# The order max, max, score, score on TensorE inside a pair of heads, in a fused attention and feed-forward kernel

## The chip, the cores and the metric

The kernel runs on one core of one Trainium2 chip. The metric is the time of one execution on the device in microseconds (us), the median of several runs. Lower is better.

## The reference

One transformer block works on `x` of shape 2 x 1024 x 256 with a context memory of 77 rows. The memory is put ahead of keys and values, the tokens are masked causally, and the softmax takes off the largest score of each row before it exponentiates. A gelu feed-forward part with ternary weights follows.

```python
k = jnp.concatenate([mem_k, k], axis=2)
v = jnp.concatenate([mem_k, v], axis=2)
att = jnp.einsum('bhtd,bhsd->bhts', q, k) * (1.0 / np.sqrt(HEAD_DIM))   # 16 heads of 16
att = jnp.where(full_mask[None, None], att, -jnp.inf)                    # memory: all, tokens: causal
att = jax.nn.softmax(att, axis=-1)
y = jnp.einsum('bhts,bhsd->bhtd', att, v)
x = x + y_merged @ W_proj + b_proj
h = gelu(layernorm(x) @ ternary(W_fc).T)                                 # 256 -> 1024
x = x + layernorm(h, ln_w, ln_b) @ ternary(W_proj).T                     # 1024 -> 256
```

## The kernel before, in words

Each engine has a program of its own, written out by hand, and engines wait for each other's semaphores alone. No scheduler moves anything: what stands in a row in the code of an engine is what it runs in a row.

The attention works on 8 groups `g` of 4 heads (4 groups for each of the two batches). TensorE's function `slot(g)` runs through 14 steps. A step `s` is one block of 128 keys against up to 512 queries; `STEPS` holds its half `c` of the queries, its block and its width. The widths of steps 0 to 13 are 512, 205, 461, 333, 77 for the first 512 queries, and 512, 205, 512, 333, 512, 461, 512, 512, 77 for the others.

Two things run beside each other in a slot, one group apart:

- the scores of group `g`, with the keys on PSUM's partitions. For each pair of heads `k` two matmuls (line 1326, one for each head) fill `SC[k]`, two banks. ScalarE exponentiates them in one instruction (line 862) into `probs`. GpSimd clears what is masked on the diagonal (line 676). Two steps later `pv` multiplies `probs` with the values (line 1307; four matmuls, each of which the trace shows as two) into the bank `ACC`. There is one `SC[k]` for each pair, so a score of the next step waits for the exponential of this one (`pr_ready[k]`).
- the row maxima of group `g + 1`, which the next slot needs. They need the scores a second time, with the queries on the partitions. A unit is 128 queries against up to 512 keys, and each step takes one unit, four heads of it: `max_head` (line 1264) writes the scores of one head to one of three banks `MX`, and VectorE reduces that bank to one maximum for each row (line 1016, with a short instruction after it that reads the accumulator). The units' widths in steps 0 to 13 are 512, 205, 461, 77, 333, 512, 205, 512, 333, 512, 461, 512, 512, 77.

The three banks `MX` are used in turn, so `max_head` waits until VectorE has read the item three places earlier:

```python
def max_head(G, nu, h):
    qi, slot_, key, w = UNITS[nu]
    local = item(nu, h)
    bank_wait(G - 1, local)
    rows = slice(h % 2 * HALF, h % 2 * HALF + HALF)
    pe.matmul(MX[local % MXB][:, 0:w], stq[rows, G, h // 2, qi * P:(qi + 1) * P],
              stk[rows, G, h // 2, key:key + w], start=True, stop=True).then_inc(mx_full, 1)
```

All these matmuls contract over 64 rows of the array: even heads use rows 0 to 63, odd heads rows 64 to 127, so two of different halves can run at the same time. The score matmuls of a pair are issued odd head first (`for r in (1, 0)`). `pv` uses all 128 rows.

Below, the four maximum matmuls of a step are called M0 to M3, the two score pairs S0 and S1, the four multiplications by values PV, and VectorE's four maxima D0 to D3. Before the change a step on TensorE is M0, S0, M1, M2, S1, M3, PV. Steps 0 and 7 have one transpose more after PV (line 1272, `turn_rows`). It brings the finished maxima into rows, takes a place in the ring of the `MX` banks, is read by ScalarE (line 814) and placed by four DMAs (line 457) that S0 of step 5 and of the next slot's step 0 wait for (`mr_ld`). Slot 0 has no PV in its first two steps. Slot 7, the last one, has no maxima (`more` is false), and the first group's maxima are computed ahead of slot 0, between the projections.

Of the kernel before, what the change touches and what calls it, by code (L numbers as in the profile page):

```python
# [127 lines left out]
def item(nu, h):  # L128

    return HG * nu + h + sum(nu > at for at in ROWS_AT)  # L130
# [13 lines left out]
def build(nc, x, ctx_in, w_attn, b_attn, w_proj, b_proj, w_fc, ln_w, ln_b, w_out, out):  # L144
# [6 lines left out]
    with ExitStack() as es:  # L151
# [994 lines left out]
        def _(pe):  # L1146
# [78 lines left out]
            def fold_norm():  # L1225

                for which, rows in enumerate((fold, wT)):
                    pe.wait_ge(w2_ready, 3 + which)
                    pe.matmul(CC[:, which, :], ones[:, :], rows[:, 0, :], start=True, stop=True, skip_group_check=True)\
                        .then_inc(cc_full, 1)  # L1230
# [22 lines left out]
            def bank_wait(g, local):  # L1253
                signal, count = bank_free(g, local)
                if count > 0:
                    pe.wait_ge(signal, count)
# [10 lines that stand above are left out]
            def turn_rows(q, which, g):  # L1267

                local = rows_item(which)

                wait_apart(pe, bank_free(g, local), (mp_ready, q + 1))
                pe.transpose(MT[local % MXB], mparts[:, :, :, :, :].rearrange("p r h a i -> p (r h a i)"), identt[:, :])\
                    .then_inc(mx_full, 1)

            def project(n):
                if isinstance(n, int):
                    pe.wait_ge(late_ld, 48)
                pe.wait_ge(ynT_ready, n + 1)
                for tt in range(TT):
                    if not_first(n) and tt % 2 == 0:  # L1280
                        pe.wait_ge(gel_ready, HJ * n - 1 + tt // 2)
                    for k in range(KD):
                        ins = pe.matmul(FC[tt // 2][:, (tt % 2) * D:(tt % 2 + 1) * D], ynT[:, k, tt * P:(tt + 1) * P],
                                        wpr[:, k, :], start=(k == 0), stop=(k == KD - 1), skip_group_check=True)
                    if tt % 2 == 1:
                        ins.then_inc(pj_full, 1)

            def turn_norm(n, bank):
                for tt in range(TT):
                    pe.wait_ge(xn3, TT * n + tt + 1)  # L1290
                    for k in range(KD):
                        ins = pe.transpose(bank[:, k, tt * P:(tt + 1) * P], xn[:, tt, k * P:(k + 1) * P], ident[:, :])  # L1292
                ins.then_inc(ln_full, 1)

            def pv(g, s):
                c, j, col, tok, w = STEPS[s]
                rows = P if j < KB - 1 else LAST
                if j == 0:
                    pe.wait_ge(y_ready[1 - c], PRIME + g + c)
                for h in range(HG):  # L1300
                    if h % 2 == 0:
                        if DIAG[s] is None:
                            pe.wait_ge(pr_ready[h // 2], PRIME + NS * g + s + 1)
                        else:
                            done = sum(d is not None for d in DIAG[:s + 1])
                            pe.wait_ge(sel_ready[h // 2], NDIAG * g + done)
                    ins = pe.matmul(ACC[32 * h:32 * h + VD, col:col + w], vst[g // GB][0:rows, j, g % GB * HG + h, :],  # L1307
                                    probs[(NS * g + s) % PB][0:rows, h, 0:w], start=(j == 0),
                                    stop=(s == CEND[c]), skip_group_check=True)
                ins.then_inc(pv_done, 1)  # L1310

            def slot(g):
                more = g < NG - 1
                for s, (c, j, col, tok, w) in enumerate(STEPS):
                    rows = P if j < KB - 1 else LAST
                    if s == NS - 1 and not more:
                        turn_norm(0, LN0)
                    for k in range(2):
                        if more:
                            max_head(g + 1, s, 2 * k)  # L1320
                        pe.wait_ge(pr_ready[k], PRIME + NS * g + s)
                        if j == 0 and k == 0:
                            pe.wait_ge(mr_ld, 16 * HG * (CB * g + c + 1))
                        for r in (1, 0):
                            of = slice(r * HALF, r * HALF + HALF)
                            ins = pe.matmul(SC[k][0:rows, r, 0:w], stk[of, g, k, j * P:j * P + rows],  # L1326
                                            stq[of, g, k, tok:tok + w], start=True, stop=True)
                        ins.then_inc(sc_full[k], 1)
                        if more:
                            max_head(g + 1, s, 2 * k + 1)  # L1330
                    if NS * g + s >= LAG:
                        pv(*divmod(NS * g + s - LAG, NS))
                    if s == ROWS_AT[0]:
                        turn_rows(CB * g + 1, 0, g)
                    if s == PROJECT_AT and not more:
                        fold_norm()
                        project(0)
                    if s == ROWS_AT[1] and more:
                        turn_rows(CB * g + 2, 1, g)
# [38 lines left out]
            for g in range(NG):  # L1378
                slot(g)
# [75 lines left out]
```

## Time and profile before

| | |
|---|---|
| median of 3 runs | 464.43 us (461.55 to 465.14) |
| time of the profiled execution | 461.56 us |
| its span, first to last instruction | 459.8 us |
| mean granted TensorE clock | 0.984 |
| slots 0 to 6, with maxima | 92.8 us to 304.2 us |
| slot 7 | 304.2 us to about 338 us |
| busy in the whole span | PE 86%, VectorE (DVE) 73%, ScalarE (ACT) 59%, GpSimd (POOL) 41% |

The profiled execution is 2.9 us under the median of the runs; outside of its span lie 1.8 us. The page divides the span into 40 slices of 11.5 us; the slots with maxima are slices 9 to 26. An engine whose slices show 9 there is busy nearly all the time, but whether it sets the pace is told by what it and the others wait for.

### The profile page before, as it was taken

The numbers are of one execution on the slowest core, as the hardware profiler recorded it, in microseconds if no ns is written. First come the engines' busy times: TensorE is split into PE (matmuls) and PEld (weight loads), VectorE is DVE, ScalarE is ACT, GpSimd is POOL, SyncE is SP. The second block draws the span as 40 slices with busy tenths as digits, with TensorE's granted clock in tenths as the row PEclk, the third lists the DMA queues.
The fourth block names the chain that finished last, engine by engine and source line by source line (L and its number), as shares of the span: only waits on it lengthen the run. The fifth ranks groups of instructions, "written<-read, shape, count | busy, mean of one in ns | idle before, by whom it ended". The sixth has DMA issues, their size and how long they took to land.

```text
span 459.8 us, 8391 instructions
## 1 busy us (share of the span) xinstructions
PE 396.2 (86%) x2538; PEld 173.3 (38%) x2538; DVE 336.0 (73%) x1130; ACT 269.2 (59%) x383; POOL 186.6 (41%) x280
## 2 busy tenths in 40 slices
PE   1796899979989989999898998886789898998975
PEld 0352544522222222222222222212337656766564
DVE  5647286879999999999998999940429478386371
ACT  2464433478788787898888878887573050140310
POOL 6642996034261362532314123132446183172430
PEclk9999899989999999999999999999999999898999
DMA  8454232200000000000100000005514123000001
GB/s 271 150 187 141 51 113 76 88 3 24 1 26 24 25 25 1 26 26 1 48 3 25 26 1 31 29 24 150 140 38 131 37 63 97 23 23 23 23 1 46
DMA packets 23627, 25.76 MB, mean 56 GB/s; under 512 B 5114, under 2 KB 18785, under 8 KB 23458
## 3 DMA queue, kind: packets, MB, share of 16 engines
q1 hardware_dynamic: 22736, 25.01, 17.1%
q8 instruction: 18, 0.29, 0.3%
q10 hardware_dynamic: 850, 0.27, 0.2%
q14 instruction: 23, 0.19, 0.1%
HBM read 12.05 MB, written 6.42 MB: 40 GB/s over the span
## 4 chain that ended last, share of the span: by engine, by line
PE 52%; DVE 17%; issue 14%; POOL 7%; ACT 5%; DMA 3%; SPq 1%; DVEq 0%; POOLq 0%; ACTq 0%
PE ps L1264 16%; PE ps L1307 11%; DVE junk L1016 11%; PE ps L1405 7%; PE ps L1180 5%; PE ps L1195 4%; PE ps L1326 4%; PE ps L1394 3%; DVE mpart L1016 3%; DMA stq<-r_scr 2%; POOL stq L711 2%; POOL probs L701 2%; POOL stq L651 2%; ACT probs L862 1%; DMA ctx_t<-in_ctx 1%
## 5 line engine op out<-in xcount | busy, mean ns | idle before, releaser
L1016 DVE CUSTOM_DVE_ANT_0 junk<-ps,window 128x512 bf16<-128x512 f32 (+3 forms) x448 | 219.8, 544 | 23.5 <-PE ps L1264 20.8
L862 ACT ACTIVATE probs<-ps,scales 128x1024 f32<-128x1024 f32 (+4 forms) x224 | 186.3, 883 | 47.4 <-PE ps L1326 46.3
L1264 PE MATMUL ps<-stk,stq 64*128 64x512 f16 (+3 forms) x448 | 118.7, 330 | 24.4 <-DVE mpart L1016 17.9
L676 POOL TENSOR_SCALAR_AFFINE_SELECT probs<-probs 128x256 f32<-128x256 f32 (+3 forms) x160 | 58.3, 369 | 151.6 <-ACT probs L862 150.1
L1326 PE MATMUL ps<-stq,stk 64*128 64x512 f16 (+4 forms) x448 | 97.1, 327 | 7.2 <-ACT probs L862 6.9
L1264 PEld LDWEIGHTS ps<-stk,stq 64*128 64x128 f16 x448 | 35.1, 93 | 154.7 <-DVE mpart L1016 142.6
L1307 PE MATMUL ps<-probs,vst 128*17 128x512 f32 (+5 forms) x896 | 92.6, 486 | 0.2
L1405 PE MATMUL ps<-w,stk 128*128 128x257 f32 x256 | 60.8, 397 | 4.4 <-DVE stk L1116 3.4
L1405 PEld LDWEIGHTS ps<-w,stk 128*128 128x128 f32 x256 | 50.5, 199 | 13.5 <-DVE stk L1116 4.2
L880 ACT ACTIVATE stk<-ps 128x512 f32<-128x512 f32 x32 | 19.0, 596 | 32.9 <-PE ps L1394 32.9
L1016 DVE DVE_READ_ACCUMULATOR2_ANT mpart<- 128x1 f32 x448 | 37.1, 83 | 0.0
L1180 PE MATMUL ps<-xkT,wqk 128*128 128x512 f32 x64 | 33.6, 655 | 2.2 <-ACT xkT L743 2.1
L1326 PEld LDWEIGHTS ps<-stq,stk 64*128 64x128 f16 x448 | 24.9, 96 | 20.9 <-ACT probs L862 17.9
L1097 DVE TENSOR_REDUCE stk<-probs 128x512 f32<-128x2048 f32 x8 | 29.7, 3752 | 3.8 <-POOL probs L701 3.8
L1394 PE MATMUL ps<-vst,fcT 128*128 128x512 f16 x128 | 28.5, 379 | 0.8 <-ACT stk L880 0.8
L964 DVE SCALAR_TENSOR_TENSOR parts<-ps,bqk,parts 128x512 f16<-128x512 f32 x16 | 12.0, 750 | 18.8 <-ACT parts L749 18.8
L842 ACT ACTIVATE vst<-ps 128x512 f16<-128x512 f32 x8 | 4.3, 594 | 36.2 <-PE ps L1292 36.2
L696 POOL TENSOR_TENSOR rs_h<-ve_h,nhalf 128x2 f32<-128x2 f32 x8 | 5.6, 702 | 44.4 <-DVE ve_h L1114 44.4
L1307 PEld LDWEIGHTS ps<-probs,vst 128*17 128x17 f32 (+1 forms) x896 | 15.1, 95 | 21.3 <-issue 17.2
L749 ACT ACTIVATE parts<-ps,bqk 128x512 f16<-128x512 f32 x16 | 10.9, 684 | 19.5 <-PE ps L1180 19.4
L1107 DVE COPY moments<-ps 128x4 f32<-128x4 f32 x8 | 1.3, 158 | 26.7 <-PE ps L1413 26.7
L701 POOL TENSOR_TENSOR probs<-stk 128x512 f32<-128x512 f32 x16 | 19.2, 1230 | 3.1 <-ACT stk L880 3.1
(133 smaller groups left out, 366.9 us busy)
## 6 DMA issues: line engine op xcount, KB each, us to landing
y_scr<-ystage SPq DMA_DIRECT2D x16, 256.0 KB, 2.0
x_a<-in_x SPq DMA_DIRECT2D x6, 512.0 KB, 6.3
stq<-parts SPq DMA_DIRECT2D x24, 128.0 KB, 2.1
stk<-parts SPq DMA_DIRECT2D x24, 128.0 KB, 2.1
stq<-y_scr SPq DMA_DIRECT2D x8, 256.0 KB
stq<-r_scr SPq DMA_DIRECT2D x8, 256.0 KB
out<-stk SPq DMA_DIRECT2D x8, 256.0 KB, 2.1
wT<-in_x SPq DMA_DIRECT2D x2, 512.0 KB, 5.4
```

The lines of the kernel that those rows point to most:

```text
L676: pool.affine_select(out=part, in_=part, compare_op=ALU.is_ge, fill=0.0, base=tok + a + MEM - P * j, pattern=[[0, 2], [1, dw]], channel_mu ...
L701: pool.tensor_tensor(sq[0][:, j, :], gel[j], gel[j], ALU.mult).then_inc(sq_ready[0], 1)
L862: act.activation(probs[(NS * g + s) % PB][0:rows, 2 * k:2 * k + 2, 0:w], SC[k][0:rows, :, 0:w], ACT.Exp, scale=scales[0:rows, 3:4]).then_i ...
L880: act.activation(gel[j], FC[j % 2], ACT.Gelu).then_inc(gel_ready, 1)
L1016: dve.tensor_tensor_reduce(junk[local % MXB][:, 0:w], MX[local % MXB][:, 0:w], window[:, start:start + w], 1.0 / SHIFT, LOWEST, ALU.add, A ...
L1097: dve.tensor_reduce(halves[half][:, :], sq[half][:, :, :].rearrange("p j t -> p t j"), AX.X, ALU.add).then_inc(ssq_ready, 1)
L1180: ins = pe.matmul(QK[m % 2], wqk[:, k, m, :], xkT[:, k, first:first + CH], start=(k == 0), stop=(k == KD - 1))
L1264: pe.matmul(MX[local % MXB][:, 0:w], stq[rows, G, h // 2, qi * P:(qi + 1) * P], stk[rows, G, h // 2, key:key + w], start=True, stop=True). ...
L1307: ins = pe.matmul(ACC[32 * h:32 * h + VD, col:col + w], vst[g // GB][0:rows, j, g % GB * HG + h, :], probs[(NS * g + s) % PB][0:rows, h, 0 ...
L1326: ins = pe.matmul(SC[k][0:rows, r, 0:w], stk[of, g, k, j * P:j * P + rows], stq[of, g, k, tok:tok + w], start=True, stop=True)
L1394: ins = pe.matmul(FC[j % 2], fcT[:, k, j, :], part[:, k, :], start=(k == 0 and part is hi), stop=(k == KD - 1 and part is lo))
L1405: pe.matmul(FO[:, tt % 2, 0:D + 1], gel[j][:, tt * P:(tt + 1) * P], w2[:, j, 0:D + 1], start=(j == 0), stop=(j == HJ - 1), skip_group_chec ...
```

## The change

M1 moves ahead of S0, and M3 moves ahead of S1. Nothing is added and nothing removed, and every matmul keeps its operands, its bank and its waits. A step on TensorE is now M0, M1, S0, M2, M3, S1, PV. The change is under `if more`, so slot 7 stays as it was.

```diff
                     for k in range(2):
                         if more:
                             max_head(g + 1, s, 2 * k)
+                            max_head(g + 1, s, 2 * k + 1)
                         pe.wait_ge(pr_ready[k], PRIME + NS * g + s)
                         if j == 0 and k == 0:
                             pe.wait_ge(mr_ld, 16 * HG * (CB * g + c + 1))
@@
                             ins = pe.matmul(SC[k][0:rows, r, 0:w], stk[of, g, k, j * P:j * P + rows],
                                             stq[of, g, k, tok:tok + w], start=True, stop=True)
                         ins.then_inc(sc_full[k], 1)
-                        if more:
-                            max_head(g + 1, s, 2 * k + 1)
                     if NS * g + s >= LAG:
                         pv(*divmod(NS * g + s - LAG, NS))
```

TensorE's program at step 11 of slot 2, to the first matmul of step 12. `ps` is PSUM, 1264 are the M, 1326 the scores, 1307 is PV; `x2` are two alike in a row. Before:

```order
L1264 MATMUL ps<-stk,stq 128x512 [waits mx_read]
L1326 MATMUL ps<-stq,stk 128x512 [waits pr_ready0]
L1326 MATMUL ps<-stq,stk 128x512
L1264 MATMUL ps<-stk,stq 128x512 [waits mx_read] x2
L1326 MATMUL ps<-stq,stk 128x512 [waits pr_ready1]
L1326 MATMUL ps<-stq,stk 128x512
L1264 MATMUL ps<-stk,stq 128x512 [waits mx_read]
L1307 MATMUL ps<-probs1,vst0 17x512 [waits pr_ready0]
```

The same place of TensorE's program after the change (the scores have line 1327 there):

```order
L1264 MATMUL ps<-stk,stq 128x512 [waits mx_read] x2
L1327 MATMUL ps<-stq,stk 128x512 [waits pr_ready0]
L1327 MATMUL ps<-stq,stk 128x512
L1264 MATMUL ps<-stk,stq 128x512 [waits mx_read] x2
L1327 MATMUL ps<-stq,stk 128x512 [waits pr_ready1]
L1327 MATMUL ps<-stq,stk 128x512
L1307 MATMUL ps<-probs1,vst0 17x512 [waits pr_ready0]
```

The last M of the step, whose bank is free only when VectorE has read D0 of the same step, stood right ahead of PV and has the pair S1 between itself and PV now.

TensorE's program in step 1 of slot 2, right after the transpose of `turn_rows`. Before:

```order
L1272 MATMUL ps<-identt,mparts 32x128 [waits mp_ready,mx_read,const_ready]
L1264 MATMUL ps<-stk,stq 128x205 [waits mx_read]
L1326 MATMUL ps<-stq,stk 128x205 [waits pr_ready0]
L1326 MATMUL ps<-stq,stk 128x205
L1264 MATMUL ps<-stk,stq 128x205 [waits mx_read]
L1264 MATMUL ps<-stk,stq 128x205 [waits mt_read]
```

And after:

```order
L1272 MATMUL ps<-identt,mparts 32x128 [waits mp_ready,mx_read,const_ready]
L1264 MATMUL ps<-stk,stq 128x205 [waits mx_read] x2
L1327 MATMUL ps<-stq,stk 128x205 [waits pr_ready0]
L1327 MATMUL ps<-stq,stk 128x205
L1264 MATMUL ps<-stk,stq 128x205 [waits mt_read]
```

S0 stands behind the bank of M1 now, that is behind D3 of the step before. The programs of the four other engines are the same instructions in the same order.

## Rows read from the trace of the kernel before

**Rows 1.** The page: busy tenths of VectorE and granted TensorE clock in 40 slices.

```profile
DVE  5647286879999999999998999940429478386371
PEclk9999899989999999999999999999999999898999
```

**Rows 2.** Windows, one slot each: us, busy time of each engine (instructions), clock, DMA.

```profile
153.77:183.71 29.94, 27.30 (x231) 7.22 (x228) 27.86 (x114) 24.71 (x32) 12.29 (x28) 1.00 0.05 19
...
273.52:304.15 30.63, 27.25 (x230) 7.21 (x226) 28.55 (x115) 24.72 (x32) 8.16 (x25) 1.00 0.07 23
```

**Rows 3.** Waits in slot 2 (153.77 to 183.71): us in total, times, longest.

```profile
PEld ps L1264 <- DVE mpart L1016: 19.2, 39, 0.9
```

**Rows 4.** Timeline of TensorE, step 11 of slot 2: start us, us, what.

```profile
176.70 0.39 PE L1264 MATMUL ps<-stk,stq 64*128 64x512 f16 x1
176.70 0.60 PE L1326 MATMUL ps<-stq,stk 64*128 64x512 f16 x2
176.93 0.85 PE L1264 MATMUL ps<-stk,stq 64*128 64x512 f16 x2
177.40 0.60 PE L1326 MATMUL ps<-stq,stk 64*128 64x512 f16 x2
178.00 0.39 PE L1264 MATMUL ps<-stk,stq 64*128 64x512 f16 x1
178.32 1.05 PE L1307 MATMUL ps<-probs,vst 128*17 128x512 f32 x8
179.31 0.39 PE L1264 MATMUL ps<-stk,stq 64*128 64x512 f16 x1
```

**Rows 5.** Timeline of VectorE, D0 of steps 11 and 12 of slot 2.

```profile
177.25 0.69 DVE L1016 CUSTOM_DVE_ANT_0 junk<-ps,window 128x512 bf16<-128x512 f32 x1
...
179.84 0.69 DVE L1016 CUSTOM_DVE_ANT_0 junk<-ps,window 128x512 bf16<-128x512 f32 x1
```

**Rows 6.** Timeline of TensorE, M0 of steps 1, 6, 13; M1, M2 and S1 of step 1.

```profile
156.40 0.26 PE L1264 MATMUL ps<-stk,stq 64*128 64x205 f16 x1
...
156.90 0.26 PE L1264 MATMUL ps<-stk,stq 64*128 64x205 f16 x2
156.99 0.25 PE L1326 MATMUL ps<-stq,stk 64*128 64x205 f16 x2
...
165.97 0.26 PE L1264 MATMUL ps<-stk,stq 64*128 64x205 f16 x1
...
181.81 0.20 PE L1264 MATMUL ps<-stk,stq 64*128 64x77 f16 x1
```

**Rows 7.** Timeline of VectorE, D0 of steps 1, 6 and 13.

```profile
156.81 0.38 DVE L1016 CUSTOM_DVE_ANT_0 junk<-ps,window 128x205 bf16<-128x205 f32 x1
...
166.66 0.37 DVE L1016 CUSTOM_DVE_ANT_0 junk<-ps,window 128x205 bf16<-128x205 f32 x1
...
182.29 0.24 DVE L1016 CUSTOM_DVE_ANT_0 junk<-ps,window 128x77 bf16<-128x77 f32 x1
```

**Rows 8.** Timeline of TensorE, slot 0: M0 of its step 1.

```profile
95.31 0.26 PE L1264 MATMUL ps<-stk,stq 64*128 64x205 f16 x1 [0.35 <-DVE mpart L1016]
```

**Rows 9.** The exponentials of step 2 (ScalarE), their second mask (GpSimd), their PV (TensorE).

```profile
158.34 1.95 ACT L862 ACTIVATE probs<-ps,scales 128x922 f32<-128x922 f32 x2
...
160.42 0.41 POOL L676 TENSOR_SCALAR_AFFINE_SELECT probs<-probs 128x256 f32<-128x256 f32 x1 [0.51 <-ACT probs L862]
...
162.77 0.97 PE L1307 MATMUL ps<-probs,vst 128*17 128x461 f32 x8
```

**Rows 10.** The page: the weight loads of M, busy us, mean ns.

```profile
L1264 PEld LDWEIGHTS ps<-stk,stq 64*128 64x128 f16 x448 | 35.1, 93 | 154.7 <-DVE mpart L1016 142.6
```

**Rows 11.** Windows: step 2 of slot 0, and step 2 of slot 2.

```profile
96.77:100.35 3.58, 3.58 (x16) 0.73 (x17) 2.84 (x12) 2.11 (x3) 1.30 (x4) 0.53 0.02 5
157.74:160.24 2.50, 2.43 (x21) 0.54 (x18) 2.50 (x11) 2.50 (x4) 1.01 (x3) 1.00 0.27 106
```

## The prediction

> **What bounds the kernel now.** I read the page's slices first [rows 1]. VectorE is at 9 through the slots with maxima and the TensorE clock is at full speed there but for one slice, so only these seven slots matter; the change touches nothing else. The windows [rows 2] then say how full each engine is in a slot of 29.94 us: VectorE 27.86, TensorE 27.30, ScalarE 24.71. VectorE looks like the bound, yet it is idle for 2.1 us in each slot, and the slots repeat to a hundredth. The waits [rows 3] show the reason. TensorE (its weight loads, which carry the wait) waits for VectorE 39 times in a slot, 19.2 us in total. A loop in which TensorE waits for VectorE, and VectorE in turn is idle at times, is a chain that passes through both.
>
> The timeline gives that chain [rows 4, 5]. Step 11 of slot 2 starts with M0 at 176.70. D0 follows at 177.25 (0.55 later: M0 has to run and VectorE to see it). M3 needs the bank of D0 and starts at 178.00 (0.75: D0 and the read of its accumulator). PV follows M3 at 178.32 (0.32), and the next M0 follows PV at 179.31 (0.99). The four legs are 2.61 us, which is the step. D0 of the next step comes 2.59 us after D0 of this one. VectorE's own work in a step of width 512 is four times 0.61, or 2.44 us (a long instruction of 0.69 us overlaps the next by 0.08), so it has only 0.15 us to spare, and TensorE's leg from M3 through PV to the next M0 is what no one hides. S0 and S1 are not on the chain. Before the change S1 starts at 177.40, in the 0.6 us in which TensorE waits for D0 anyway.
>
> **What the change does to that chain.** M3 still starts when D0 has been read. But S1 now stands between M3 and PV, so the third leg grows by S1. TensorE starts in order, and S1 begins with the odd head, whose rows M3 occupies; the even head then runs beside it. So the pair costs one passage of its columns, not two. Its price for 512 columns is the distance of two matmuls on the same rows: M0 and S0 start at 176.70, the next pair at 176.93 [rows 4], 0.22 to 0.23 us. For 205 columns the same distance is 0.09 (156.90 to 156.99) [rows 6], in proportion. So the pair costs 0.22 in the six steps of width 512, 0.20 in the two of 461, 0.14 in the two of 333, 0.09 in the two of 205 and 0.03 in the two of 77: 1.32 + 0.40 + 0.28 + 0.18 + 0.06 = 2.24 us a slot.
>
> What gives some of it back is VectorE, in steps where D0 starts late because VectorE is still at the step before. Unhindered, D0 follows an M0 of width 512 by 0.53 (179.31 to 179.84) [rows 4, 5] and one of 205 by 0.41 (156.40 to 156.81) [rows 6, 7], so one of 77 by some 0.36. In step 6 it takes 0.69 (165.97 to 166.66) and in step 13 0.48 (181.81 to 182.29). If TensorE gets to these steps 0.22 us later with VectorE's work unchanged, D0 starts 0.22 and 0.12 us sooner after M0. Step 11 gives 0.02. That is 0.36 back, and 2.24 - 0.36 = 1.88 us more for each slot.
>
> The other movements I cost at nothing, for these reasons. **M1 ahead of S0**: M1 takes the place that the first score had beside M0, and S0 starts 0.22 later with both heads at once, when its second head started before, so the exponential starts as before. In steps 1 and 8 (after the transpose) M1 waits for D3 of the step before, so S0 goes from 156.40 to about 157.0 and its exponential 0.4 to 0.5 us later; steps 1 to 4 get 0.45 us longer in the same time, which covers the save of `ACC` and the DMAs queued behind it on SP too. **S1 after M3**: S1 starts M0 + 0.55 + 0.75 + 0.22 = 1.52 us into a step of 512 where it was 0.70, so its exponential comes 0.8 us late. Who waits for it? PV, but two steps on. The tightest case is step 2: the exponentials end at 160.29, the mask at 160.83, and PV starts at 162.77 [rows 9], 1.9 us of cover against 0.8. The pair S1 of the next step needs the bank too, but it has moved by the same amount, and ScalarE has 24.71 us of work in what are now 31.8. If this cover were gone, the price would be that of the second rival. **M2 ahead of nothing new**: it waits for D3 of the step before, as now.
>
> **Slot 0** has no PV in steps 0 and 1, and there TensorE itself waits for VectorE before the next M0 (0.35 us idle ahead of step 1) [rows 8], which hides S1. So it pays 1.88 - 0.22 - 0.09, or 1.57. Slot 6 has the same four legs in all but step 8, where VectorE inverts denominators (30.63 in place of 29.94) [rows 2]; I take the 1.88. **The sum** is 6 x 1.88 + 1.57 = 12.8 us. On the profiled execution's own time, 461.56, that is 474.4; its span would go from 459.8 to 472.6. The median of the runs was 464.43, 2.9 above the profiled one, and a new median should stand to that: 464.43 + 12.8 = 477.2. I forecast 477.
>
> **Both ends of S1's price.** It can't be under 0, and it would be 0 if PV could begin beside it or VectorE were the only bound. Above, a weight load of its own may stand in the open. Here a rule of the Trainium skill can be weighed. The rows of M0, S0 and M1 show 0.22 to 0.23 us from one matmul to the next on the same 64 rows [rows 4], and 512 columns at 2.4 GHz are 0.213, so no load shows between them. The page "TensorE: Matmul & The Clock Gate", Part 3, says that a weight load overlaps running matmuls only when the row group differs. M3 and the odd head of S1 share their rows; by that rule each S1 would show its load too, and the sum would be some 9 us more. The measured distance decides, and I take 0.22.
>
> **The rivals.**
> VectorE hides it (chance 0.07): 27.86 of 29.94 busy could mean that VectorE paces most steps and S1 fills TensorE's idle time. The 39 waits speak for it. Against it, PV and the next M0 follow M3 with no gap in step 11, and the 0.15 us to spare there is less than the 0.22 added. It would give 464 to 468.
> Late scores become the bound (0.06): S1's exponential is 0.8 us late, and in the short steps 1 to 4 and 8 that lateness could reach PV or the next S0. One stall of 0.5 us in each of two places in each slot is 7 us, 484. The 1.9 us of cover is against it.
> A load shows ahead of S1 (0.04): if M3's passage didn't hide the load of S1, 98 loads (14 steps, 7 slots) of 0.093 us [rows 10] would come on top, 9 us, 486 in all. The 0.22 of [rows 4] speaks against it.
> The clock falls (0.05): step 2 of slot 0 ran with a granted clock of 0.53, after two steps in which TensorE was less busy for want of PV, and took 3.58 us against 2.50 [rows 11]. A slot stretched to 31.8 us has TensorE 6% less busy; if one step in each slot fell so, 7 x 1.1 = 8 us come on top, 485. A shift of the one low stretch moves the total by 1 us at most, either way.
> Faster (0.03): M1 and M3 earlier keep VectorE fed. Its idle time in the narrow steps would close, and if S1 ran wholly beside M3's other rows and PV, nothing would be paid for it. That is at most VectorE's idle time, 2.1 us a slot [rows 2]; a third of it in seven slots is 4.9 us, 459.5. It decides for a gain only where D1 or D3 waits for a matmul that stood behind scores. M3 starts by D0's read at 178.00 both before and after, so it is not such a one.
>
> **How the numbers follow.** My forecast has a chance of 0.75, with a range of its own from 471 (the low base of 461.56, and a quarter less) to 481. The range of 470 to 484 adds half of the two dearer rivals. A difference under 1% (4.6 us) can't be told from no change here. Faster by over 1%: 0.03. Within 1%: 0.07. Slower by over 1%: 0.90.
>
> **What the profile after would show.** Right: slots 1 to 5 take 31.8 us, within 0.2; in a step of 512 M3 stays 0.75 after D0, S1 starts 0.22 after M3, PV 0.54 after M3, and the step takes 2.83 in place of 2.61; VectorE's busy time in a slot stays at 27.9 and its idle time grows by 1.9; M0's distance to D0 in step 6 falls from 0.69 to about 0.47; slot 7 and all behind it unchanged. Wrong: PV still 0.32 after M3 (S1 ran beside), PV waiting for `probs` (late scores), S1 over 0.3 after M3 (a load), or low clock in the slots.

## The result

The changed kernel takes 476.65 us, the median of 4 runs (474.78 to 480.89). Before it is 464.78 us, the median of 4 runs (461.55 to 466.56). The ratio is 1.028, with a 95% interval of 1.018 to 1.037. The prediction was 477. The profiled execution took 475.42 us, with a span of 473.7 us, 13.9 more than before.

### The profile page after: what moved, and what is told of

Its sections match the earlier page's. It is cut to its first block, busy times and chain, and to the rows that moved or that the text cites. A ratio compares the mean times of both kernels' runs of the same rounds, so it can differ in the third digit from the quotient of the medians.

```text
span 473.7 us, 8391 instructions
## 1 busy us (share of the span) xinstructions
PE 393.0 (83%) x2538; PEld 171.3 (36%) x2538; DVE 337.0 (71%) x1130; ACT 273.9 (58%) x383; POOL 185.8 (39%) x280
## 4 chain that ended last, share of the span: by engine, by line
PE 57%; issue 14%; DVE 13%; POOL 7%; ACT 5%; DMA 3%; SPq 1%; DVEq 0%; POOLq 0%; ACTq 0%
PE ps L1264 15%; PE ps L1307 13%; DVE junk L1016 7%; PE ps L1404 7%; PE ps L1327 6%; PE ps L1180 5%; PE ps L1195 4%; PE ps L1393 3%; DVE mpart L1016 2%; DMA stq<-r_scr 2%; POOL stq L711 2%; POOL probs L701 2%; POOL stq L651 1%; ACT probs L862 1%; PE ps L1283 1%
## 5 line engine op out<-in xcount | busy, mean ns | idle before, releaser
L862 ACT ACTIVATE probs<-ps,scales 128x1024 f32<-128x1024 f32 (+4 forms) x224 | 192.4, 884 | 56.8 <-PE ps L1327 56.7
L1264 PE MATMUL ps<-stk,stq 64*128 64x512 f16 (+3 forms) x448 | 111.5, 331 | 43.9 <-DVE mpart L1016 41.1
L1327 PE MATMUL ps<-stq,stk 64*128 64x512 f16 (+4 forms) x448 | 91.2, 328 | 5.7 <-ACT probs L862 5.4
L1264 PEld LDWEIGHTS ps<-stk,stq 64*128 64x128 f16 x448 | 32.8, 93 | 161.5 <-DVE mpart L1016 149.0
L1097 DVE TENSOR_REDUCE stk<-probs 128x512 f32<-128x2048 f32 x8 | 29.7, 3749 | 3.8 <-POOL probs L701 3.8
L1327 PEld LDWEIGHTS ps<-stq,stk 64*128 64x128 f16 x448 | 22.8, 96 | 16.1 <-ACT probs L862 14.7
L1307 PEld LDWEIGHTS ps<-probs,vst 128*17 128x17 f32 (+1 forms) x896 | 15.1, 95 | 34.8 <-issue 26.6
```

What stands on the lines that cost most here:

```text
L862: act.activation(probs[(NS * g + s) % PB][0:rows, 2 * k:2 * k + 2, 0:w], SC[k][0:rows, :, 0:w], ACT.Exp, scale=scales[0:rows, 3:4]).then_i ...
L1097: dve.tensor_reduce(halves[half][:, :], sq[half][:, :, :].rearrange("p j t -> p t j"), AX.X, ALU.add).then_inc(ssq_ready, 1)
```

## The profile after

The page's two lines that answer to [rows 1]: busy tenths of VectorE and granted TensorE clock.

```profile
DVE  5646477879889898898898898960328758387272
PEclk9999999979999999999999999999899999898999
```

VectorE's row of nines is broken by eights. The clock has one lower slice in slot 0, as before, and a new one in slot 7.

The windows of the eight slots and of what lies behind them (columns as in [rows 2]; the first line is slot 0):

```profile
92.50:125.38 32.88, 27.77 (x210) 6.64 (x210) 28.04 (x114) 24.90 (x31) 11.62 (x26) 0.90 0.03 10
...
157.16:188.94 31.78, 26.38 (x232) 6.79 (x228) 28.01 (x114) 25.39 (x32) 12.20 (x28) 1.00 0.05 19
...
284.29:316.54 32.25, 26.38 (x230) 6.78 (x227) 28.72 (x115) 25.45 (x32) 8.06 (x25) 1.00 0.06 22
316.54:352.34 35.80, 27.38 (x216) 10.46 (x213) 7.33 (x18) 24.75 (x35) 10.82 (x24) 0.95 0.35 104
352.34:473.70 121.36, 106.47 (x492) 76.64 (x492) 73.67 (x119) 31.55 (x56) 50.08 (x38) 0.97 0.15 47
```

The same stretches before, where they are not among [rows 2]: slot 0, slot 7 and the rest.

```profile
92.80:123.83 31.03, 27.35 (x210) 7.36 (x211) 27.81 (x114) 24.26 (x31) 11.76 (x26) 0.95 0.03 11
304.15:338.46 34.31, 25.70 (x217) 9.29 (x213) 7.33 (x18) 24.78 (x35) 10.84 (x24) 1.00 0.40 109
338.46:459.80 121.34, 106.48 (x492) 76.67 (x492) 73.69 (x119) 31.56 (x56) 50.11 (x38) 0.97 0.16 47
```

Slots 1 to 5 take 31.78 us each where they took 29.94, so 1.84 more. VectorE's busy time in slot 2 is 28.01 in place of 27.86, nearly the same; its idle time has grown from 2.1 to 3.8. Slot 0 adds 1.85, slot 6 adds 1.62. That is 1.85 + 5 x 1.84 + 1.62 = 12.7 us in the seven slots. Slot 7 adds 1.5, the rest nothing, and slot 0 starts 0.3 earlier: 13.9, the difference of the spans.

TensorE and VectorE in step 11 of slot 2, which answers to [rows 4] and [rows 5]:

```profile
181.59 0.39 PE L1264 MATMUL ps<-stk,stq 64*128 64x512 f16 x2
181.81 0.38 PE L1327 MATMUL ps<-stq,stk 64*128 64x512 f16 x2
182.08 0.39 PE L1264 MATMUL ps<-stk,stq 64*128 64x512 f16 x1
182.88 0.39 PE L1264 MATMUL ps<-stk,stq 64*128 64x512 f16 x1 [0.41 <-DVE mpart L1016]
182.88 0.60 PE L1327 MATMUL ps<-stq,stk 64*128 64x512 f16 x2
183.41 1.05 PE L1307 MATMUL ps<-probs,vst 128*17 128x512 f32 x8
184.40 0.39 PE L1264 MATMUL ps<-stk,stq 64*128 64x512 f16 x2
```

```profile
182.12 0.69 DVE L1016 CUSTOM_DVE_ANT_0 junk<-ps,window 128x512 bf16<-128x512 f32 x1
...
184.57 0.08 DVE L1016 DVE_READ_ACCUMULATOR2_ANT mpart<- 128x1 f32 x1
184.93 0.69 DVE L1016 CUSTOM_DVE_ANT_0 junk<-ps,window 128x512 bf16<-128x512 f32 x1 [0.28 <-PE ps L1264]
```

| leg in step 11 | before | after |
|---|---|---|
| M0 to D0 | 0.55 | 0.53 |
| D0 to M3 | 0.75 | 0.76 |
| M3 to PV | 0.32 | 0.53 |
| PV to the next M0 | 0.99 | 0.99 |
| the step | 2.61 | 2.81 |

M3 starts at 182.88, when VectorE has read D0. The row of S1 begins with it: one of its two matmuls starts at 182.88 beside M3 and, as its 0.60 us against 0.39 for one show, the other a passage of 0.21 behind it. PV starts 0.53 after M3. VectorE has finished D3 by 184.65 and waits 0.28 us for the first matmul of the next step, where the same gap was 0.06 us before (179.78 to 179.84).

## The experiments

Every number for a slot below is of one profiled execution and is read as above. Where the runs' own medians differ by less than 1%, the slots decide: where the clock stays up, slots 1 to 5 of one execution repeat within 0.02 us, but for one slot that is 0.07 to 0.10 us longer in three of the last kernels.

**Each half of the change alone.**

```diff
-                            max_head(g + 1, s, 2 * k + 1)
+                            if k == 0:                       # first_pair; k == 1 in second_pair
+                                max_head(g + 1, s, 2 * k + 1)
...
+                        if more and k == 1:                  # first_pair; k == 0 in second_pair
+                            max_head(g + 1, s, 2 * k + 1)
```

> Only the first pair is in the new order: M0, M1, S0, M2, S1, M3, PV. My theory (the chain): the change costs what S1 adds between M3 and PV, so this half costs nothing. A slot takes 29.95 to 30.0 us (29.94 before), PV follows M3 by 0.32 us as before, and the time is that of before within 0.3%. The rival that two maxima in a row, or S0 behind the bank of M1, is what costs: half or all of the 1.84 us a slot, 30.9 to 31.8 us, the time up by 6 to 13 us.

> Only the second pair is in the new order: M0, S0, M1, M2, M3, S1, PV. The chain theory: all of the cost, a slot of 31.8 us, PV 0.53 us after M3 in a step of 512, the time up by 12 to 13 us (2.8%). The rival that S0 behind M1 costs: half of it or nothing, 29.9 to 30.9 us a slot.

Slot 2 of the kernel with only the first pair changed, then of the one with only the second pair changed:

```profile
154.62:184.58 29.96, 27.36 (x230) 7.61 (x227) 27.86 (x114) 24.61 (x32) 12.27 (x28) 1.00 0.05 19
```

```profile
157.33:189.10 31.77, 26.41 (x231) 6.77 (x228) 28.01 (x114) 25.42 (x32) 12.20 (x28) 1.00 0.05 19
```

The first half costs 0.02 us a slot, the second 1.83. The medians say the same of the cost: 462.37 us with a ratio of 0.995 (0.991 to 0.999) for the first pair, and 475.41 us with 1.024 (1.015 to 1.032) for the second. The 0.5% by which the first looks faster is not in its slots, and nothing here explains it. In the first kernel S0 of step 1 starts 0.50 us after M0, behind the bank of M1, as the prediction had described; its lateness costs nothing. The rival that M1's wait ahead of S0 matters is out.

**Maxima two and two, scores out of the way.**

```diff
+                    for what in "01ab23P":       # digits: M; a, b: S0, S1; P: PV
+                        if what in "0123":
+                            if more:
+                                max_head(g + 1, s, int(what))
+                        elif what in "ab":
+                            scores("ab".index(what))
+                        elif NS * g + s >= LAG:
+                            pv(*divmod(NS * g + s - LAG, NS))
```

> Maxima stay two and two together, but both score pairs stand ahead of M2: M0, M1, S0, S1, M2, M3, PV. Nothing but maxima stands between D0's release of M3 and PV. The chain theory: PV follows M3 by 0.32 us, a slot takes 29.9 to 30.0 us, the time is that of before within 0.5%, with S1 as early as it can be. If two maxima in a row ahead of PV cost something by themselves (a drain, a load), the slot is over 30.5 us.

Slot 2 took 29.97 us and the median was 463.83 (ratio 0.999, 0.995 to 1.003). Maxima in a row ahead of PV cost nothing. So neither the new neighbourhood of M2 and M3 nor a load between them is the cause; S1's place is.

**What was added to the leg, doubled.** The order is `"0123abP"`.

> Both score pairs stand between M3 and PV: M0, M1, M2, M3, S0, S1, PV. What the change put into the leg from M3 to PV is doubled. The chain theory: PV follows M3 by 0.75 us in a step of 512 (0.32, and twice 0.22), the step takes 3.05 us, and a slot 34.1 to 34.8 us, twice the 1.84 us added or some more, since both exponentials now start late and ScalarE has its two in a row after them; span up by 29 to 34 us. If a fixed cost for maxima in a row were the cause (a drain, a load), the slot would stay near 31.8 to 32.5 us.

TensorE in step 11 of slot 2 of this kernel:

```profile
204.97 0.39 PE L1264 MATMUL ps<-stk,stq 64*128 64x512 f16 x1 [0.60 <-DVE mpart L1016]
204.98 0.81 PE L1324 MATMUL ps<-stq,stk 64*128 64x512 f16 x4
205.72 1.05 PE L1307 MATMUL ps<-probs,vst 128*17 128x512 f32 x8
206.71 0.39 PE L1264 MATMUL ps<-stk,stq 64*128 64x512 f16 x2
```

PV follows M3 by 0.75: 0.32, 0.53 and 0.75 with no, one and two pairs between. The step takes 3.03. That part came as expected. The whole did not: 532.2 us in one run, 67 more than before where 29 to 34 were expected, and an undisturbed slot of 35.40 where 34.1 to 34.8 were. Its windows, two in slot 2 and then the undisturbed slot 5:

```profile
167.70:173.95 6.25, 4.35 (x42) 1.53 (x40) 4.73 (x19) 3.84 (x6) 1.68 (x6) 1.00 0.00 0
173.95:201.30 27.35, 24.40 (x129) 4.57 (x125) 15.07 (x63) 13.88 (x18) 8.59 (x16) 0.50 0.06 21
...
300.09:335.49 35.40, 26.82 (x232) 7.55 (x228) 28.24 (x114) 24.36 (x32) 8.09 (x25) 1.00 0.05 17
```

In slots 2 to 4 the granted clock fell to half, 1.2 GHz, for 27 us each; TensorE was busy 4.35 of the 6.25 us ahead of the fall in slot 2, which are steps 0, 1 and half of step 2. A slot so disturbed takes 44 us, and slot 1, with two low stretches of 3.4 us, took 38.3. TensorE's busy time ahead of the fall does not tell why: the first 5.95 us of slot 2 and of slot 5, in which no fall came, are alike.

```profile
167.70:173.65 5.95, 4.19 (x40) 1.42 (x36) 4.43 (x17) 3.56 (x6) 1.38 (x6) 1.00 0.00 0
300.09:306.04 5.95, 4.20 (x40) 1.42 (x36) 4.43 (x17) 3.56 (x6) 1.38 (x6) 1.00 0.00 0
```

Slot 5, without a fall, takes 35.40 us, 5.46 more than before. Of these twice 1.84 is 3.7; the other 1.8 us come mainly in narrow steps: step 1 takes 1.82 us in place of 1.34, step 6 1.84 in place of 1.57 and step 13 2.32 in place of 1.90. Both exponentials now start late there (ScalarE waits 11.0 us for scores in slot 5, against 5.1 in slot 2 before).

**S1 behind PV.** The order is `"01a23Pb"`.

> S1 stands behind PV: M0, M1, S0, M2, M3, PV, S1. PV follows M3 by 0.32 us again, but the next M0 has S1 ahead of it. If the whole chain M3, PV, next M0 counts, and not the place between M3 and PV, the slot takes at least the 31.8 us of the change (S1 adds its 0.22 to the leg from PV to M0 in its place). The rival of late scores sees S1 another 1.0 to 1.2 us later than in the change: if lateness of the scores costs anything, it shows here as more than 31.8 us, by my reckoning up to 33, in the narrow steps 1, 3, 4 and 13, where the next S0 or S1 would wait for ScalarE. If only the place between M3 and PV counted, it would be 29.9 us.

TensorE in step 11 of slot 2, and the windows of the slot, of its step 1 and its step 2:

```profile
194.21 0.38 PE L1264 MATMUL ps<-stk,stq 64*128 64x512 f16 x2
...
195.49 0.39 PE L1264 MATMUL ps<-stk,stq 64*128 64x512 f16 x1 [0.41 <-DVE mpart L1016]
195.80 1.05 PE L1307 MATMUL ps<-probs,vst 128*17 128x512 f32 x8
196.79 0.39 PE L1324 MATMUL ps<-stq,stk 64*128 64x512 f16 x2
197.02 0.38 PE L1264 MATMUL ps<-stk,stq 64*128 64x512 f16 x2
```

```profile
167.37:201.58 34.21, 28.44 (x232) 7.56 (x231) 28.15 (x114) 24.46 (x32) 11.98 (x27) 0.95 0.05 17
...
170.44:172.26 1.82, 0.95 (x17) 0.49 (x17) 0.81 (x5) 1.71 (x3) 0.28 (x1) 1.00 0.00 0
...
172.26:176.02 3.76, 3.50 (x18) 0.59 (x18) 2.83 (x12) 2.01 (x3) 1.23 (x3) 0.69 0.19 71
```

PV is back at 0.31 after M3, and the next M0 comes 1.22 after PV in place of 0.99. The step takes 2.81 us, to the hundredth that of the change. So what counts is the whole way from M3 to the next M0, not the place between M3 and PV. The slot is longer than in the change, 34.21 us (499.61 us in one run): step 1 takes 1.82 with ScalarE busy for 1.71 of it and TensorE for 0.95. What TensorE waits for there is the bank of the transpose:

```profile
171.71 0.26 PE L1264 MATMUL ps<-stk,stq 64*128 64x205 f16 x2 [0.87 <-ACT mrows L814]
```

ScalarE reads that bank (line 814) only behind the late exponential of step 0, and M2 needs the bank. So late scores cost time here, by way of a maximum and not of PV. The kernel with both pairs behind M3 has the same wait of 0.87 us in step 1 of its slot 5. In each of slots 1 to 5 the clock falls in step 2 (in slot 2 0.69 on average, 3.76 us against 2.50 before). The slot was expected at 33 us at most. Two of the three dearer rivals of the prediction, late scores and the clock, are thus real mechanisms of this kernel. In slots 1 to 6 of the change neither shows; at which delay of S1 they begin was not measured.

**The finding turned round.** If what lies from M3 to the next M0 sets the pace, PV itself should go ahead of the last maxima where the step before leaves VectorE idle.

```diff
+ORDER = {4: "0a12P3b", NS - 1: "0a1P23b"}
+                    for what in ORDER.get(s, "0a12b3P"):
```

> The order of before in 12 steps. In step 4 it is M0, S0, M1, M2, PV, M3, S1, and in step 13 M0, S0, M1, PV, M2, M3, S1. There PV is long (461 and 512 columns) and stood between the last maxima and the next step, in which VectorE waited 1.0 and 0.5 us for its first. The chain theory, turned to use: with PV taken off the leg from M3 to the next M0, and S1 back on it only where it has 77 columns (0.03 us), step 4 falls from 2.17 to about 1.5 us and step 13 from 1.90 to about 1.25, step 5 and step 0 give back 0.2 of it, and a slot takes 28.8 us. Seven slots gain 7.5 us: a span of 452, 1.6% under before. The rival that VectorE paces the slots (27.9 of 29.94 us busy) would leave 29.9; late masks or scores would show as PV waiting, up to 30.5.

The median was 461.42 us, ratio 0.996 (0.993 to 1.000), and a slot took 29.81 us, not 28.8. Step 4 fell to 1.45 as expected, but step 5 rose from 2.30 to 2.75, and step 13 rose to 2.03. The timelines at the end of slot 2 of this kernel, TensorE's and then VectorE's, say why:

```profile
183.14 0.21 PE L1265 MATMUL ps<-stk,stq 64*128 64x77 f16 x2
183.18 0.21 PE L1325 MATMUL ps<-stq,stk 64*77 64x77 f16 x2
183.99 0.39 PE L1265 MATMUL ps<-stk,stq 64*128 64x512 f16 x1 [0.60 <-DVE mpart L1017]
```

```profile
183.69 0.24 DVE L1017 CUSTOM_DVE_ANT_0 junk<-ps,window 128x77 bf16<-128x77 f32 x1
183.85 0.08 DVE L1017 DVE_READ_ACCUMULATOR2_ANT mpart<- 128x1 f32 x1
183.97 0.20 DVE L1029 TENSOR_REDUCE negm<-mpart 128x16 f32<-128x48 f32 x1
```

The last scores are issued at 183.18, but M0 of the next slot waits until D3 is read at 183.93. A slot has 58 items for three banks and starts again with the first bank, which is the one that D3 used. With PV last, that wait was hidden. And after steps 4 and 13 VectorE has the reduction of 0.20 us (line 1029), which the reckoning had left out: in step 5 M0 came early and D0 0.99 us after it. Two kernels, step_4_only and five_steps, test that reading; seven_steps was planned before it.

> PV early in step 4 alone: M0, S0, M1, M2, PV, M3, S1; step 13 as before. In the kernel with both steps changed, step 13 took 2.03 us in place of 1.90, with M0 of the next slot waiting 0.6 us for D3: the ring of the three MX banks starts anew in each slot of 58 items, so the first M0 of a slot takes the bank that D3 has just read. If that is why the step lost, leaving it as before gives 0.13 us a slot back: 29.7 us (29.81 with both), step 4 about 1.45 and step 5 about 2.75. If step 4's gain was also due to step 13, the slot is back at 29.9.

> As the kernel with PV early in steps 4 and 13, and also PV ahead of the last maxima in steps 2, 3, 6, 8 and ahead of M3 in step 12. By the same reckoning a slot takes 28.6 us, 0.2 less again, which is near VectorE's own 27.9. It risks more: PV comes sooner after its exponentials, by up to 1 us of the 1.9 us of cover in step 2. If that cover is used up, a slot takes over 29 us, and it is no better than the kernel with two steps changed.

> Orders chosen with the ring's restart taken into account. Step 4: M0, M1, M2, PV, M3, S0, S1. Step 6: M0, M1, PV, S0, M2, M3, S1. Step 11: M0, S0, M1, S1, M2, PV, M3. Step 12: M0, PV, M1, M2, S0, S1, M3. Step 13: PV, M0, M1, M2, M3, S0, S1. The others as before. By the chain, with D3 of step 13 now early and its scores, of 77 columns, last, a slot takes 29.0 us: steps 11 and 12 together 5.2 (5.1 before), step 13 1.35 in place of 1.90, step 4 1.5 in place of 2.17, step 5 2.7. Seven slots gain 6.4 us, a span of 453.5. If the scores of step 12, which come late, hold up ScalarE, or the first mask after them PV, a slot takes 29.5 or more, no better than the kernel with seven steps changed (29.56).

```diff
+ORDER = {4: "0a12P3b"}                                        # step_4_only
+ORDER = {2: "a0b12P3", 3: "0a1P2b3", 4: "a012P3b", 6: "0Pa12b3",
+         8: "012aP3b", 12: "01a2bP3", NS - 1: "0a1P23b"}     # seven_steps, run together with pv_early
+ORDER = {4: "012P3ab", 6: "01Pa23b", NS - 3: "0a1b2P3",
+         NS - 2: "0P12ab3", NS - 1: "P0123ab"}               # five_steps
```

The kernel with only step 4 changed took 29.69 us in slot 2 (29.7 expected), 0.12 less than with step 13 too, and 460.18 us in one run. The one with seven steps took 29.56 us (28.6 expected) and 458.54 us, ratio 0.989 (0.984 to 0.995). The one with five steps took 29.06 us, as expected. Its slot, and steps 11, 12 and 13 of it:

```profile
151.91:180.97 29.06, 27.07 (x226) 7.91 (x227) 27.80 (x115) 24.32 (x33) 12.05 (x27) 1.00 0.05 19
174.40:176.40 2.00, 2.00 (x21) 0.53 (x17) 2.00 (x9) 1.71 (x3) 0.41 (x1) 1.00 0.00 0
176.40:179.59 3.19, 3.19 (x29) 0.79 (x26) 3.13 (x11) 2.02 (x3) 0.03 (x1) 1.00 0.00 0
179.59:180.97 1.38, 0.81 (x12) 0.43 (x9) 1.25 (x11) 1.25 (x3) 0.37 (x2) 1.00 0.00 0
```

It has a median of 459.19 us over 12 runs, ratio 0.986 (0.982 to 0.990), so it is faster than before and than the change. Its time doesn't tell it from the kernel with seven steps. Its span, 456.6, is 3 us over the 453.5 expected: two stretches at half clock behind the slots with maxima (318.6 and 356.2, 3.4 us each) were not there before. Slot 7 took 36.1 us in place of 34.3, and all behind it 122.4 in place of 121.3. VectorE is now busy 27.80 of 29.06 us, so little is left to win by the order alone.

## Why the prediction was right, and where steps of it missed

Point by point:

- **The chain M0, D0, M3, PV as what paces a slot** was right. The table of legs shows that three of them kept their length to 0.02 us, and the fourth took all of S1. The step got 0.20 longer for it, 0.22 forecast.
- **The price of S1** (0.22 for 512 columns, less in proportion) was right: 0.21 measured between M3 and PV (0.53 less 0.32), and 0.22 for the second pair. One detail of it missed. S1 was said to start 0.22 after M3, with the two heads side by side. One of its matmuls starts beside M3, and only the other follows M3 by a passage. The odd head shares M3's rows, so the early one should be the even head, though it is issued second. The record of the early one also carries the semaphore increment that the program puts on the head issued second. The pair costs one passage either way. The weight load that the third rival feared does not show. Both loads of S1 stand beside M3's passage:

```profile
182.88 0.10 PEld L1327 LDWEIGHTS ps<-stq,stk 64*128 64x128 f16 x2
```

  The Trainium skill, "TensorE: Matmul & The Clock Gate", Part 3, says that a load overlaps running matmuls only when the row group differs, which would have put the odd head's load in the open here. The trace disagrees, with 0.21 us for 0.213 us of columns.
- **What VectorE gives back** was right. M0 to D0 in step 6 fell from 0.69 to 0.48 (M0 at 170.20, D0 at 170.68), in step 13 from 0.48 to 0.35. Step 6 as a whole got 0.12 shorter (1.57 to 1.45), though S1 stands in its leg too. A slot got 1.84 longer; 1.88 was forecast.
- **The cover of late scores** held: PV starts after M3 by 0.32 and the passage of S1 in the steps of 512, with nothing on top. The prediction named PV waiting for `probs` as a sign of being wrong, and the waits of slot 2 have such a line:

```profile
PEld ps L1307 <- ACT probs L862: 0.8, 2, 0.4
```

  Its two waits are in steps 9 and 11. PV follows M3 by 0.53 there as in steps 0, 5, 7 and 12, and the exponentials that PV needs, of two steps earlier, had ended over 2.5 us before it in every step of the slot. So it is a wait that the view lays to the last event, and no stall. The lateness itself was mis-sized. S1 was put at 1.52 us into the step and starts at 1.29, with M3. Its exponential was to come 0.8 late and starts 0.29 late (1.94 us after M0 in place of 1.65), because before the change it had to wait for the exponential of S0 in any case. Two of them in a row ended 2.76 us after M0 (179.46), and the second one now ends 3.05 after it (184.64). Before, then after:

```profile
177.34 2.12 ACT L862 ACTIVATE probs<-ps,scales 128x1024 f32<-128x1024 f32 x2 [0.29 <-PE ps L1326]
```

```profile
183.53 1.11 ACT L862 ACTIVATE probs<-ps,scales 128x1024 f32<-128x1024 f32 x1 [0.17 <-PE ps L1327]
```

  Its statement that S0 of step 1 would start 0.6 us late was too large: 0.29 in the change, since D3 of the step before had finished sooner.
- **Slot 0** was mis-sized: 1.85 for 1.57. The low-clock stretch after its first steps was 6.83 us long in place of the one of [rows 11], on which the forecast had put at most 1 us either way. In the kernel with only the second pair changed that stretch was as short as before, and its slot 0 took 32.66 us, 1.63 more than before.
- **Slot 6** was mis-sized the other way: 1.62 for 1.88. Part of VectorE's inversion, which used to add 0.69 us, now falls in idle time (the slot is 0.47 longer than its neighbours).
- **"Slot 7 and all behind it unchanged"** missed by 1.5 us. The window of that stretch, at half clock:

```profile
335.82:339.23 3.41, 3.41 (x10) 2.70 (x9) 0.26 (x1) 0.00 (x0) 2.74 (x3) 0.50 0.36 110
```

  Ahead of it TensorE was busy 2.21 of 5.32 us. Before, the same place (2.10 of 5.04 us busy) was not followed by a fall. The kernel with only the first pair changed, whose slots take 29.96 us, has low clock in slot 7 too (35.92 us), and the one with PV early in two steps has not. So the 1.5 us need not be owed to the new order; no run here tells what decides it.
- **The base** was mis-sized, and the last digits of the 477 are luck. 12.7 us in the slots was forecast as 12.8; with the 1.5 of slot 7, less the 0.3 by which slot 0 starts earlier, it is 13.9 on the span. The profiled execution is thus 1.0 us above the 474.4 forecast for it. The new median, though, lies 1.2 us above its profiled execution, where the forecast carried over the 2.9 of before. The two misses have opposite signs, and 0.6 us is left of them.

VectorE's 9s in the slices were the trap of the page: an engine busy for 93% of a slot did not pace it by itself.

## What to carry to other kernels

Where two engines pass a small ring of buffers to and fro, follow one buffer round and list what the issuing engine does between being released and the next release it gives; work put into that stretch has a price. Here it was the full price within 0.02 us in the wide steps, and less where the other engine was still behind. Work that stands ahead of the wait is free as long as it fits into it, so fill the time before the wait, not after it. Before moving long work across a wait, look for the place where the ring starts anew: a wait hidden by that work comes out there.

## What the runs showed of the hardware

An order of the same work can go with a far lower clock of TensorE. In the one execution of the kernel with both pairs behind M3, three slots ran at 1.2 GHz for 27 us each and took 44 us in place of 35.4. Slot 5, with the same order and the same busy time in its first steps, kept 1.00, so what decides it stays open. The change itself, with TensorE busy for 26.38 of 31.78 us in a slot, kept 1.00 in slots 1 to 6.

Two matmuls on the same 64 rows followed each other at the pace of their columns, 0.21 to 0.23 us for 512, in the steps read here. And a matmul on the other 64 rows seems to start ahead of one that was issued before it, as in S1 behind M3; that rests on the rows it needs and on the semaphore increment in its record, and no run tested it. Maxima of equal width that share the array (M0 with M1) gained nothing over the mixed pairs of before.
